# An attention pipeline on one core: own order for its first two units and own end for its last, a norm in two passes, weights in quarters

## What was changed

For the first two units TensorE, VectorE and ScalarE get an order of their own (`filling`, `fill`), and the eight small copies of signs are issued by ScalarE where GpSimd issued them. The last unit gets its own end: half of its second block of weighted values, its sums, their transposes and its residual are done in the step before, its remaining half and the output projection follow in two parts, its Newton steps are on VectorE in three operations each where GpSimd had four, and it is stored in two halves. In all units of the third stage, the norm centres with gamma in one pass and scales with beta in a second, where there were three. The feed-forward weights (`w1`, `w2`) are loaded in four quarters over four steps, where they were loaded at one place.

```diff
-    "dve_norm_out": (11, 14, 15), "pe_hidden": (9, 10, 10, 11), "act_relu": (9, 10, 10, 11),
+    "dve_centre": 11, "dve_norm_out": (14, 15), "pe_hidden": (9, 10, 10, 11), "act_relu": (9, 10, 10, 11),
...
+    "act_load_ffn": 14, "pe_last_residual": 9, "pe_last_sums": 12, "dve_last_normalise": 12, "pe_last_ctx": 13, "pe_last_weigh": 12,
...
+                if is_last(d):
+                    for m in range(HALVES):
+                        sp.wait_ge(ln_out, HALVES * d.batch + m + 1)
+                        apart(sp, sp_passed)
+                        sp.dma_start(t["out"][d.batch][m * P:(m + 1) * P], res[d.p][:, m]
+                                     ).then_inc(stored[d.p] if m else last_stored, 16)
+                elif d.stage == 2:
                     eng_out = t["out"][d.batch].rearrange("(t p) e -> p t e", p=P)
-                    sp.wait_ge(ln_out, d.batch + 1)
+                    sp.wait_ge(ln_out, HALVES * (d.batch + 1))
...
-                if d.valid:
+                if d.valid and not is_last(d):
                     load_res(d)
+                if c.valid and is_last(c):
+                    load_res(c)
...
-                    reached(pe, m_out, a, BLOCKS, 1, back=1)
+                    if a.u_min > 1:
+                        reached(pe, m_out, a, BLOCKS, 1, back=1)
...
-            def weigh_values(c, j, ahead):
-                reached(pe, exp_done, c, HEADS, BLOCK_SLOTS * (j + 1))
+            def weigh_values(c, j, ahead, groups=(0, 1)):
+                reached(pe, exp_done, c, HEADS, BLOCK_SLOTS * j + 4 * (groups[-1] + 1))
                 if j == 0:
                     reached(pe, v_out, c, 1, 1)
                     reached(pe, m_out, c, BLOCKS, BLOCKS)
                     if ahead.valid:
                         reached(pe, k_out, ahead, HALVES, HALVES)
...
+                to = ps_t[0] if groups == (1,) else ps_o
+                for g in groups:
                     for k in range(HALVES):
                         for i in range(4):
-                            last = mm(ps_o[32 * i:32 * i + 32, g * TOKENS:(g + 1) * TOKENS],
+                            last = mm(to[32 * i:32 * i + 32, g * TOKENS:(g + 1) * TOKENS],
                                       v_c[c.p][:, k, BLOCK_SLOTS * j + 4 * g + i, :],
                                       probs[:, j, 4 * g + i, k * TOKENS:(k + 1) * TOKENS],
                                       start=(k == 0), stop=(k == HALVES - 1), tile_position=(0, 32 * i))
-                last.then_inc(pv_mm, 1)
+                last.then_inc(pv_mm if groups[-1] == 1 else last_pv, 1)
...
+            def turn_last_sums(c, groups):
+                reached(pe, max_set, c, 2 * HEADS, 2 * HEADS)
+                if groups[0] == 0:
+                    reached(pe, sums_out, c, BLOCKS, 1)
+                else:
+                    pe.wait_ge(last_sums, groups[0] - 1)
+                    pe.wait_ge(last_normed, HALVES)
+                for q in range(HALVES):
+                    for g in groups:
+                        last = nc.tensor.transpose(ps_s[q][:, g * P:(g + 1) * P], sums[:, g, q * P:(q + 1) * P], ident[:])
+                last.then_inc(last_turned, 1)
+            def turn_last_ctx(c, f):
+                pe.wait_ge(last_normed, HALVES * (f + 1))
+                reached(pe, m_out, c, BLOCKS, BLOCKS)
+                reached(pe, v_out, c, 1, 1)
+                for q in range(HALVES):
+                    last = nc.tensor.transpose(ps_a[:, f * TOKENS + q * P:f * TOKENS + (q + 1) * P],
+                                               ctx_tok[:, q, f * P:(f + 1) * P], ident[:])
+                last.then_inc(last_ctx_turned, 1)
+            def last_residual(c):
+                landed(pe, res_ready, c, 16)
+                reached(pe, ctx_out, c, HALVES, HALVES, back=1)
+                reached(pe, d_done, c, 1, 1, back=1)
+                for m in range(HALVES):
+                    for k in range(HALVES):
+                        mm(ps_d[m][:, k * P:(k + 1) * P],
+                           res[c.p][:, k, m * P:(m + 1) * P], ident[:], start=(k == 0), stop=False,
+                           skip_group_check=True)
+            def last_out(d, k):
+                pe.wait_ge(last_ctx_out, k + 1)
+                for m in range(HALVES):
+                    last = mm(ps_d[m][:, 0:WIDTH], ctx_feat[:, k, m * P:(m + 1) * P],
+                              wo[d.stage][:, k, :], start=False, stop=(k == HALVES - 1), skip_group_check=True)
+                    if k == HALVES - 1:
+                        last.then_inc(last_o_mm, 1)
+            def finish(d):
+                weigh_values(d, 1, d, (1,))
+                for g in (2, 3):
+                    turn_last_sums(d, (g,))
+                last_out(d, 0)
+                turn_last_ctx(d, 1)
+                last_out(d, 1)
             def step(e, a, b, c, d):
+                if d.valid and is_last(d):
+                    finish(d)
+                    return
+                filling = a.valid and a.u_min <= 1
                 for k in range(HEADS):
+                    if c.valid and is_last(c) and k == AT["pe_last_sums"]:
+                        turn_last_sums(c, (0, 1))
+                    if filling and k == 0:
+                        for m in range(HALVES):
+                            project_q(a, m)
+                        count_blocked(a, d)
+                        if a.u_min == 1:
+                            for m in range(HALVES):
+                                project_v(a, m)
+                    if filling and k == 2 * a.u_min:
+                        for m in range(HALVES):
+                            project_k(a, m)
...
+                    if c.valid and is_last(c) and k == AT["pe_last_weigh"]:
+                        weigh_values(c, 1, a, (0,))
+                    if c.valid and is_last(c) and k == AT["pe_last_residual"]:
+                        last_residual(c)
+                    if c.valid and is_last(c) and k == AT["pe_last_ctx"]:
+                        turn_last_ctx(c, 0)
...
-            def norm_out(d, part):
-                dve.wait_ge(rstd_set, (d.batch + 1) * NEWTON_OPS)
-                if part == 0:
-                    landed(dve, res_ready, d, 16)
-                    for m in range(HALVES):
-                        out = nc.vector.tensor_scalar(res[d.p][:, m], ps_d[1][:, m * WIDTH:(m + 1) * WIDTH],
-                                                      aggr[:, m, 0:1], rstd[:, NEWTON % 2, m:m + 1],
-                                                      ALU.subtract, ALU.mult)
-                        out.then_inc(d_done if m == HALVES - 1 else d_half_done, 1)
-                elif part == 1:
-                    reached(dve, d_done, d, 1, 1)
-                    reached(dve, d_half_done, d, 1, 1)
-                    nc.vector.tensor_tensor(res[d.p][:], res[d.p][:],
-                                            gamma[:, None, :].broadcast_to([P, HALVES, WIDTH]),
-                                            ALU.mult).then_inc(ln_gamma, 1)
-                else:
-                    dve.wait_ge(ln_gamma, d.batch + 1)
-                    nc.vector.tensor_tensor(res[d.p][:], res[d.p][:],
-                                            beta[:, None, :].broadcast_to([P, HALVES, WIDTH]),
-                                            ALU.add).then_inc(ln_out, 1)
+            def centre(d):
+                dve.wait_ge(ln_aggr, (d.batch + 1) * 2)
+                landed(dve, res_ready, d, 16)
+                for m in range(HALVES):
+                    out_sum = ps_d[m][:, 0:WIDTH] if is_last(d) else ps_d[1][:, m * WIDTH:(m + 1) * WIDTH]
+                    nc.vector.scalar_tensor_tensor(out=res[d.p][:, m], in0=out_sum,
+                                                   scalar=aggr[:, m, 0:1], in1=gamma[:], op0=ALU.subtract, op1=ALU.mult
+                                                   ).then_inc(d_done if m == HALVES - 1 else d_half_done, 1)
+            def last_rstd(d):
+                dve.wait_ge(guess, (d.batch + 1) * 3)
+                for i in range(NEWTON):
+                    now, new = rstd[:, i % 2], rstd[:, (i + 1) % 2]
+                    nc.vector.scalar_tensor_tensor(out=newton[:, 0], in0=now, scalar=-0.5, in1=now, op0=ALU.mult, op1=ALU.mult
+                                                   ).then_inc(last_newton, 1)
+                    dve.wait_ge(last_newton, 3 * i + 1)
+                    nc.vector.tensor_tensor(newton[:, 1], newton[:, 0], var_eps[:], ALU.mult).then_inc(last_newton, 1)
+                    dve.wait_ge(last_newton, 3 * i + 2)
+                    nc.vector.scalar_tensor_tensor(out=new, in0=newton[:, 1], scalar=1.5, in1=now, op0=ALU.add, op1=ALU.mult
+                                                   ).then_inc(last_newton, 1)
+                    dve.wait_ge(last_newton, 3 * i + 3)
+            def norm_out(d, m):
+                if not is_last(d):
+                    dve.wait_ge(rstd_set, (d.batch + 1) * NEWTON_OPS)
```

(163 more changed lines are left out.)

9 lines of the change are left out of this document (5 added, 4 removed).

## The computation

```python
# stage 0, stage 1, feed-forward
x = tgt + _mha(tgt, tgt, sWq, sbq, sWk, sbk, sWv, sbv, sWo, sbo, tgt_mask, H)
x = x + _mha(x, encoder_out, cWq, cbq, cWk, cbk, cWv, cbv, cWo, cbo, src_tgt_mask, H)
x = x + (jax.nn.relu(x @ W1 + b1) @ W2 + b2)
# stage 2
scores = jnp.einsum('bhqd,bhkd->bhqk', q, k) / np.sqrt(D_K)
scores = jnp.where(mask[:, None, :, :] == 1, jnp.float32(-1000000000.0), scores)
ctx = jnp.einsum('bhqk,bhkd->bhqd', jax.nn.softmax(scores, axis=-1), v)
out = jnp.einsum('bsd,ed->bse', concat, W_O) + residual
mu = jnp.mean(out, axis=-1, keepdims=True)
var = jnp.mean((out - mu) ** 2, axis=-1, keepdims=True)
return (out - mu) * jax.lax.rsqrt(var + LN_EPS) * gamma + beta
```

## The kernel as it stood

| | before |
|---|---|
| median of 3 runs | 710.38 us |
| profiled execution: its own time / its span | 712.01 us / 710.2 us |
| TensorE (PE) busy | 663.0 us, 93% of the span |
| ScalarE (ACT) busy | 434.2 us, 61% |
| VectorE (DVE) busy | 409.4 us, 58% |
| GpSimd (POOL) busy | 261.5 us, 37% |
| chain that ended last: PE / issue / DMA / DVE / ACT / POOL | 82% / 4% / 4% / 3% / 3% / 2% |

### Its profile

How to read it: one execution, slowest core, us unless ns; L and a number is a source line. 1 busy time by engine, 2 the same in 40 slices (tenths; PEclk the granted TensorE clock), 3 DMA queues, 4 the chain that set the end, 5 groups by cost and what they waited for, 6 DMA issues and landing times.

```text
span 710.2 us, 16626 instructions
## 1 busy us (share of the span) xinstructions
PE 663.0 (93%) x5328; PEld 563.2 (79%) x5328; DVE 409.4 (58%) x1323; ACT 434.2 (61%) x859; POOL 261.5 (37%) x289
## 2 busy tenths in 40 slices
PE   3489999998999999999999999999999999999982
PEld 3467888887888888888889898888888878887652
DVE  3367767765776762626262626262626887788722
ACT  3337768675768774646464746464646767676550
POOL 4744546341454262222222322222223564452111
PEclk9779999999999999999999999999999999999998
DMA  3755655548565482424242424242424446635001
GB/s 109 111 101 114 175 131 116 114 122 222 129 138 117 117 180 47 114 46 112 45 112 46 135 46 136 47 135 46 135 47 136 136 107 145 153 76 108 24 24 45
DMA packets 83428, 74.53 MB, mean 105 GB/s; under 512 B 16048, under 2 KB 82480, under 8 KB 83360
## 3 DMA queue, kind: packets, MB, share of 16 engines
q1 hardware_dynamic: 79696, 67.93, 41.6%
q10 hardware_dynamic: 2544, 3.21, 1.5%
q0 software_dynamic: 1120, 2.53, 1.2%
HBM read 28.69 MB, written 6.29 MB: 49 GB/s over the span
## 4 chain that ended last, share of the span: by engine, by line
PE 82%; issue 4%; DMA 4%; DVE 3%; ACT 3%; POOL 2%; SPq 1%; ACTq 0%; DVEq 0%; POOLq 0%
PE ps_s L463 13%; PE ps_o L525 11%; PE ps_t L507 11%; PE ps_a L420 8%; PE ps_d L591 8%; PE ps_d L580 8%; PE ps_t L503 5%; PE ps_d L554 4%; PE ps_o L420 4%; PE ps_d L537 3%; PE ps_d L561 2%; DMA q_stack<-m_rows 2%; PE ps_d L564 1%; DVE ps_s L685 1%; PE ps_d L544 1%
## 5 line engine op out<-in xcount | busy, mean ns | idle before, releaser
L876 ACT ACTIVATE probs<-ps_t 128x512 f32<-128x512 f32 x384 | 227.3, 599 | 174.7 <-PE ps_t L507 172.0
L685 DVE CUSTOM_DVE_ANT_0 ps_s<-ps_s,bias 128x256 f32<-128x256 f32 x384 | 155.1, 449 | 128.4 <-PE ps_s L463 127.5
L679 DVE TENSOR_REDUCE mx<-ps_s 128x2 f32<-128x512 f32 x192 | 132.4, 690 | 110.0 <-PE ps_s L463 108.7
L507 PE MATMUL ps_t<-q_stack,k_first 100*128 100x256 f32 x384 | 115.6, 384 | 0.0
L463 PE MATMUL ps_s<-k_second,q_stack 96*128 96x256 f32 x384 | 92.8, 324 | 5.2 <-DVE mx L685 5.1
L525 PE MATMUL ps_o<-probs,v_c 128*32 128x256 f32 x1536 | 93.1, 383 | 1.1 <-ACT probs L876 0.7
L463 PE MATMUL ps_s<-k_first,q_stack 96*128 96x256 f32 x384 | 86.0, 307 | 8.1 <-ACT k_first L849 7.7
L974 POOL TENSOR_TENSOR q_parts<-qf,q_parts 128x512 fp32r<-128x512 f32 x24 | 30.5, 1272 | 143.7 <-ACT q_parts L842 143.6
L463 PEld LDWEIGHTS ps_s<-k_first,q_stack 96*128 96x128 f32 x384 | 60.4, 194 | 28.8 <-issue 22.9
L507 PEld LDWEIGHTS ps_t<-q_stack,k_first 100*128 100x128 f32 x384 | 77.3, 201 | 5.3
L503 PE MATMUL ps_t<-bias_c,ident 128*128 128x512 bf16 x192 | 76.5, 398 | 4.4 <-DMA q_stack<-m_rows 4.1
(11 more groups left out here) (112 smaller groups left out, 1035.2 us busy)
## 6 DMA issues: line engine op xcount, KB each, us to landing
q_stack<-q_parts SPq DMA_DIRECT2D x144, 128.0 KB, 3.2
k_second<-k_parts SPq DMA_DIRECT2D x144, 128.0 KB, 3.8
x_wait<-res SPq DMA_DIRECT2D x16, 256.0 KB, 2.9
xq<-x_wait SPq DMA_DIRECT2D x16, 256.0 KB, 2.9
xkv<-in_ctx SPq DMA_DIRECT2D x16, 256.0 KB, 4.1
res<-x_wait SPq DMA_DIRECT2D x16, 256.0 KB, 2.8
raw<-in_mask SPq DMA_DIRECT2D x16, 256.0 KB, 4.2
xq<-in_x SPq DMA_DIRECT2D x16, 128.0 KB, 2.7
```

Of the source, the lines that this page charges most:

```text
L507: last = mm(ps_t[slot % 2][:, k * TOKENS:(k + 1) * TOKENS], k_stack[0:MAX_ROWS, pair_of(slot), k * P:(k + 1) * P], q_stack[j][c.p][0:MAX_R ...
L679: nc.vector.tensor_reduce(mx[b.p][:, :, place[0], place[1], place[2]], ps_s[slot % 2][:].rearrange("p (t q) -> p t q", t=HALVES), AXIS.X, ...
L685: nc.vector.tensor_tensor_reduce(at, at, bias[b.p][:, q], 1.0, -HUGE, ALU.add, ALU.max, mx[b.p][:, q, place[0], place[1], place[2]:place[2 ...
L876: nc.scalar.activation(probs[:, block_of(slot), slot % BLOCK_SLOTS], ps_t[slot % 2][:], ACT.Exp, scale=SCALE).then_inc(exp_done, 1)
```

## On the chip

| | before | after |
|---|---|---|
| median of 7 runs | 711.52 us (707.38 to 717.58) | 693.59 us (691.95 to 697.49) |
| profiled execution: its own time / its span | 712.01 / 710.2 us | 697.49 / 695.6 us |

What follows compares the result with a forecast made beforehand. TensorE was taken as the bound in the middle of the kernel, with gains only at the two ends and one small gap: 6.5, 7.5 and 1 us, together 15 us, giving 695.4 us, range 688 to 702.

Steps and rivals of the forecast that it cites:

- the sum of 15 us: Whole kernel: 6.5 us at the start, 7.5 us at the end and 1 us from spreading the feed-forward weights.
- VectorE's third pass: Middle of the kernel: TensorE is busy all 120 us from 310 to 430 us, the norm's third pass off its path.
- The start: First 60 us, TensorE busy 34.86: signs on ScalarE and the second unit split and projected earlier win 6.5 us.
- the copy of unit 0's row maxima: At the start: landing at 44.55 us before, expected 3 to 4 us earlier, no longer behind the second unit's stacks.
- my hedge of 1.5 us: At the start: first unit's scores may start later behind the second unit's projections, so 6.5 us counted, not 8.
- The end: Serial tail of 20 us from 690.08 us: weighing, copies, transposes, residual, Newton steps and a norm pass give 7.5 us.
- The Newton steps: In the tail, 701.30 to 704.90 us: a part of their 3.6 us goes, 1.7 us.
- the weighing left behind the last exponential: In the tail, from 690.08 us: half of the weighing goes, 1 us.
- The weights: Between 165 and 180 us: spreading the feed-forward weights fills part of the 1.8 us gap, 1 us.

Runs made afterwards that it cites:

- the first experiments: Four parts put back one at a time in the changed kernel: start 694.86 us, weights loaded whole 694.79, three norm passes in units 16 to 21 698.11, own end 697.05.

## Looking back

### Why the prediction was right, and which of its steps was wrong

The time was forecast as 695.4 us and came out at 693.59, inside the range of 688 to 702. But the sum of 15 us was right by compensation, and one of its first statements was wrong.

**The main cause: the norm in three passes was on the path.** I wrote that VectorE's third pass lies off the path, and gave it nothing outside the tail. The norm in two passes is the largest part of the gain, some 6 us (4.5 in six units and 1.7 at the end). Three passes put back in six units alone cost 4.5 us (698.11 to 693.59). The intervals of these two overlap, but the trace agrees: the stretch from unit 17's last exponential to unit 22's first took 97.02 us, and 92.98 to 93.57 with two passes. The norm in two passes, alone in the kernel before, took 703.05 us where that kernel took 710.75, 7.7 us less; but of the 8.0 us between the two profiled spans only 4.4 lie where the norm runs, and the rest in stretches that it does not touch, where the kernel before had been longer at half clock. In the last unit the shorter norm also shortens the end itself: with the own end put back but two passes kept, the last exponential stood 19.1 us ahead of the end, where the kernel before had 20.8.

Two things in the old norm cost time in the third stage, beyond the mere number of passes. First, its centring had to wait for the reciprocal of the standard deviation from GpSimd, 0.42 to 0.53 us in each unit, and the row maxima behind it came late; the new centring needs only the mean. Second, an addition with two inputs in SBUF started within GpSimd's subtraction for the next unit and took 1.65 us in place of 0.68. A pass of 0.68 us with one SBUF input, added to the changed kernel at the addition's slot, cost nothing (92.98 us for the stretch, 93.57 without). Counted against that run, three passes put back delay the exponentials by 2.3 us behind the centring and by 1.7 us behind the colliding additions. The split is read from the traces; no run removed one of the two alone.

The step failed because I read it off the second stage, where TensorE was busy for 120 of 120 us from 310 to 430 us. The third stage was another place. There, before, TensorE was busy for 98.36 of 100 us and VectorE for 76.75, where the second stage's 120 us had 54.24:

```profile
530.00:630.00 100.00, 98.36 (x878) 82.55 (x876) 76.75 (x248) 69.95 (x137) 51.08 (x78) 1.00 0.56 131
```

After the change, the same line reads 99.39 for TensorE.

**The start was over-estimated.** I counted 6.5 us. With the start put back alone, the kernel took 694.86 us, so its own order is worth 1.3 us, within the runs' uncertainty. I had the copy of unit 0's row maxima land 3 to 4 us earlier, since it stood behind unit 1's stacks. It did stand behind them, but only from 38.43 us, when ScalarE had written the rows, to its issue at 40.18: 1.75 us. After, it is issued some 0.15 us behind the rows in every profiled run with this start; when the rows are ready depends on the run. In the profiled run after they were ready at 40.63, 2.2 us later than before, and the first exponential came at 45.6 us (46.0 before). TensorE's clock stood at half, 1.2 GHz, from 22.3 to 32.5 and from 35.9 to 53.0 us there:

```profile
36.00:44.00 8.00, 5.71 (x19) 3.75 (x17) 6.23 (x21) 2.00 (x5) 5.85 (x5) 0.50 0.67 134
44.00:52.00 8.00, 8.00 (x31) 6.80 (x33) 4.88 (x18) 3.71 (x8) 1.92 (x1) 0.50 0.44 67
```

In three other profiled runs with the same start (the weights or the own end put back, three passes at earlier slots) the first of these two stretches at half clock lasted 3.4 us. There the copy was issued at 35.1 to 35.4 us, some 5 us earlier than before, and the first exponential came at 39.9 to 40.2 us. So the mechanism of the forecast worked in these runs, and my hedge of 1.5 us for scores that start later was not what took the gain. A part of it was lost behind: from unit 0's first exponential to unit 1's took 20.0 to 21.3 us with the new order, and 18.6 to 20.5 us in three runs with the old one. In the three runs with the copy issued early, unit 1's first exponential came at 61.0 to 61.4 us, with 17.1 us at half clock ahead of it; with the start put back and 17.0 us at half clock it came at 63.59. At like clock, then, the order gives some 2.4 us by single runs, no more. In the other three runs with the new order it came at 65.2 to 66.9 us, with 23.9 to 27.3 us at half clock, so the clock moves it by more than the order does. What sets how long the clock stays low at the start was not tried. Putting the first two slots of scores ahead of unit 1's projections did not help (697.17 us).

**The end was about right, but the work pulled forward was not free.** I counted 7.5 us. The tail behind the last exponential went from 20.8 to 12.8 us. Of these 8.0 us, 6.3 are the own end's, as its removal alone shows, and 1.7 the norm's. But 1.4 us are paid back in the step before, where the work pulled forward stands on TensorE, which I had not counted; so the own end is worth 4.95 us by the traces, and 3.5 by the medians. The Newton steps, for which I had 1.7 us, went from 3.6 to 1.6 us, and the weighing left behind the last exponential from 1.98 to 1.07, as forecast. From unit 22's first exponential to the end the profiled pair differs by 8.8 us; the kernel before also had 3.4 us at half clock there, from 670.3 to 673.7 us, that the one after had not.

**The weights were right in mechanism and small in size.** I counted 1 us; putting the load back alone cost 1.2 us by the medians, within their intervals, and 1.3 us in the stretch of the trace where the load runs. The load of both weights at once stretched the copy of the row maxima, 16 KB, to 6.66 us, and TensorE waited 1.5 us for it. In the profiled pair it looked like 3.2 us, since the kernel before had half the clock for 3.4 us right behind the wait; the run that put the load back had the wait without the drop.

The parts put back one at a time cost 1.3, 1.2, 4.5 and 3.5 us, 10.5 together, and the medians differ by 17.9. The norm's 1.7 us in the tail, which were not put back, make it 12.2. What is left may go with the clock: the kernel before ran mostly at mean granted clocks of 0.973 to 0.979, the one after mostly at 0.984 to 0.985. The one run of the kernel before at 0.984 in the company of the first experiments had a span of 704.7 us, 13.6 above the 691.1 that is the middle of the spans after at that clock. Less idle time of TensorE goes with less time at the low clock, but the runs don't separate that from chance. So of the 17.9 us measured, some 4 were in no step of the forecast, and that the time came out so near to it is in part luck: the start gave less than counted, the norm and the clock more.

### What to carry to other kernels

A statement that an engine is off the path holds for the stage in which it was read: look at each stage's own windows, and there at the engine that feeds the bound one, before a removed pass is priced at nothing. When operations are folded, look not only at how many are left but at what the first of them still has to wait for: here the new centring no longer waited for GpSimd, 0.4 to 0.5 us per unit. Look at single durations of an elementwise pass, not only at its mean: 0.68 and 1.65 us for the same instruction told of a collision with GpSimd that a mean of 1.4 us hides. And when a copy waits in a queue, price the queue's wait by the time at which its data were ready, not by the time at which the queue's earlier work began; and compare the granted clock of two profiled runs at the same place before a difference between them is put down to the change.

### What the runs showed of the hardware

A VectorE addition of two SBUF operands (128x512) took 0.68 us alone and 1.64 to 1.80 us when it started within GpSimd's subtraction of two SBUF operands (in the kernel before and in the one with three passes put back); when it started 0.02 us ahead, the subtraction took 1.81 us in place of 1.28. Beside GpSimd's `tensor_scalar` over the mask, which reads SBUF too, both VectorE's gamma pass (0.68 us) and the two-input passes of the new norm (0.48 us) kept their length when the mask operation had started 0.56 us or more before them (0.34 us behind its start, a pass of the new norm took 0.55 us). It was another matter in the other order: in the run with gamma and beta two slots earlier, where the mask operation started within the gamma pass, it took 2.05 to 2.39 us in place of 1.93. So here too the later one can wait, but not in every order. Why the two orders differ was not tried.

A maximum over one SBUF operand of the same size, which started 0.11 us into that subtraction, kept its 0.68 us.

Moving the gamma and beta passes away from the collision, into slots right behind the centring, cost 6.8 us more than leaving them (704.94 against 698.11 us): room on an engine is a matter of the slot.
